# Experts of a macaron block: the hidden tile is made transposed, and W1 comes from a ring fetched tile by tile

## The edit

The product with W1 takes 128 x 128 pieces of W1 as the stationary operand and the transposed rows as the moving one, so the hidden tile comes out transposed, and relu writes what W2's product reads. The four transposes, VectorE's copy and one round of the stagger go. W1 is no longer resident: SyncE fetches the 512 KB of a tile's expert into one of four ring places, for every tile. W2 of all eight experts is loaded once and stays; the scratch has a place of its own, which the ring shares. The relu's tile moves from `osb` to `parts`.

```diff
-        w1s = sb("w1s", [P, E, DC, F])
+        scratch = sb("scratch", [P, TPB * (D + DX) + 4 * S])
...
-        scratch = w2s[:, E - KEPT_OUT:E].rearrange("p e c d -> p (e c d)")
+        w1_ring = scratch[:, 0:4 * DC * F].rearrange("p (r c f) -> p r c f", r=4, c=DC)
...
-            STEPS = TILES + 6
+            STEPS = TILES + 4
...
                         eng.dma_start(xs[:, u, :], xs_dram[ds(row, P), :]).then_inc(q.ld[u], 16)
+                        ge(eng, q.h, i - 3)
+                        apart(eng)
+                        e = eng.value_load(exp_tab[0:1, ds(i, 1)], min_val=0, max_val=E - 1)
+                        eng.dma_start(w1_ring[:, u], w1_rows[ds(e, 1)].rearrange("a p c f -> p (a c) f")
+                                      ).then_inc(q.w1[u], 16)
...
-                eng.wait_ge(s_w, 32 * E if q is x0 else 32 * E + 16 * KEPT_OUT)
+                eng.wait_ge(s_w, 16 * E)
...
-                        for c in range(DC):
-                            mm = nc.tensor.matmul(ps[:, 2 + w, :], xsT[:, w, c * P:(c + 1) * P],
-                                                  w1s[:, ds(e, 1), c:c + 1, :].rearrange("p a b f -> p (a b f)"),
-                                                  start=(c == 0), stop=(c == DC - 1))
+                        eng.wait_ge(q.w1[(u + 3) % 4], turns(i, u, 1))
+                        for j in range(FC):
+                            for c in range(DC):
+                                mm = nc.tensor.matmul(ps[:, 2 + w, j * P:(j + 1) * P],
+                                                      w1_ring[:, (u + 3) % 4, c, j * P:(j + 1) * P],
+                                                      xsT[:, w, c * P:(c + 1) * P],
+                                                      start=(c == 0), stop=(c == DC - 1))
                         mm.then_inc(q.h, 1)
                     if live(i, 2):
+                        e = weights_of(i - 2)
                         w = u % 2
                         ge(eng, q.relu, i - 1)
-                        ge(eng, q.hT, i - 3)
-                        for c in range(FC):
-                            mm = nc.tensor.transpose(ps[:, 4 + w, c * P:(c + 1) * P],
-                                                     hid[:, w, c * P:(c + 1) * P], ident[:])
-                        mm.then_inc(q.hTp, 1)
-                    if live(i, 3):
-                        e = weights_of(i - 3)
-                        w = (u + 1) % 2
-                        ge(eng, q.hT, i - 2)
-                        ge(eng, q.ysb, i - 4)
+                        ge(eng, q.ysb, i - 3)
...
-                        ge(eng, q.hTp, i - 2)
-                        nc.scalar.activation(hid[:, w, :], ps[:, 2 + w, :], ACT.Relu).then_inc(q.relu, 1)
+                        ge(eng, q.y, i - 2)
+                        nc.scalar.activation(hidT[:, w, :], ps[:, 2 + w, :], ACT.Relu).then_inc(q.relu, 1)
...
-                        ge(eng, q.hTp, i - 1)
-                        ge(eng, q.y, i - 3)
-                        nc.vector.tensor_copy(hidT[:, w, :], ps[:, 4 + w, :]).then_inc(q.hT, 1)
...
-                eng.dma_start(w1s[:, g:g + 1], w1_rows[:, g:g + 1]).then_inc(s_w, 16)
                 eng.dma_start(w2s[:, g:g + 1], w2_rows[:, g:g + 1]).then_inc(s_w, 16)
...
-            for e in range(E - KEPT_OUT, E):
-                eng.dma_start(w2s[:, e:e + 1], w2_rows[:, e:e + 1]).then_inc(s_w, 16)
```

More of the change, by code:

```diff
@@ L49, in macaron_kernel @@
     META = 4
-    KEPT_OUT = 5
     ASIDE = 2 + TILES - 2 * T
@@ L116, in macaron_kernel @@
         xs = flat[:, 0:4 * DX].rearrange("p (r d) -> p r d", r=4)
-        hid = flat[:, 4 * DX:4 * DX + 2 * F].rearrange("p (r d) -> p r d", r=2)
-        hidT = osb_flat[:, 0:2 * F].rearrange("p (r d) -> p r d", r=2)
+        hidT = flat[:, 4 * DX:4 * DX + 2 * F].rearrange("p (r d) -> p r d", r=2)
         attn_flat = attn[:].rearrange("p a q n -> p (a q n)")
@@ L235, in __init__ @@
                 self.xT = sem(n + "_rowsT_copied")
+                self.w1 = [sem(f"{n}_w1_loaded{r}") for r in range(4)]
                 self.h = sem(n + "_hidden_made")
                 self.relu = sem(n + "_hidden_relu")
-                self.hTp = sem(n + "_hidden_transposed")
-                self.hT = sem(n + "_hiddenT_copied")
                 self.y = sem(n + "_y_made")
@@ L519, in pads @@
                 eng.dma_start(xs_dram[ds(row, P), :], xs_dram[SPARE:SPARE + P, :]).then_inc(r.pad, 16)
+        w1_rows = w1.rearrange("e (c p) f -> e p c f", p=P)
         def expert_engines(q, r):
-            STEPS = TILES + 6
+            STEPS = TILES + 4
             def steps(eng, body):
@@ L581, in body @@
                     if live(i, 1):
-                        e = weights_of(i - 1)
                         w = (u + 1) % 2
@@ L628, in body @@
                     if live(i, 2):
-                        w = u % 2
-                        ge(eng, q.hTp, i - 1)
-                        ge(eng, q.y, i - 3)
-                        nc.vector.tensor_copy(hidT[:, w, :], ps[:, 4 + w, :]).then_inc(q.hT, 1)
[L633 to L636, removed]
+                        w, v = u % 2, (u + 2) % 4
+                        ge(eng, q.y, i - 1)
+                        ge(eng, q.w, i - 1)
                         if not isinstance(i, int):
-                            eng.wait_ge(q.add[w], (i - u) * 8 + 16 * ((u - 3) // 2))
-                        elif i >= 7:
-                            eng.wait_ge(q.add[w], 16 * ((i - 3) // 2))
+                            eng.wait_ge(q.add[w], (i - u) * 8 + 16 * ((u - 2) // 2))
+                        elif i >= 6:
+                            eng.wait_ge(q.add[w], 16 * ((i - 2) // 2))
                         nc.vector.tensor_scalar(ysb[:, v, :], ps[:, 6 + w, 0:D], wrow[:, v:v + 1], None, ALU.mult
@@ L1356, in _ @@
         def _(eng):
-            w1_rows, w2_rows = (w.rearrange("e (c p) f -> p e c f", p=P) for w in (w1, w2))
+            w2_rows = w2.rearrange("e (c p) f -> p e c f", p=P)
             def rows_in(g):
@@ L1498, in _ @@
             eng.wait_ge(x0.ysb, TILES)
-            for done in (x0.xT, x0.relu, x0.hT):
+            for done in (x0.xT, x0.relu):
                 eng.wait_ge(done, TILES)
```

## The program it belongs to

```python
def ffn(x, Wg, W1, W2):                      # D=256, F=512, E=8, TOP_K=2
    probs = softmax(xt @ Wg)
    topw, topi = top_k(probs, 2)
    topw = topw / sum(topw)
    combine = sum(one_hot(topi, E) * topw)
    h = relu(einsum('nd,edf->enf', xt, W1))
    y = einsum('enf,efd->end', h, W2)
    return einsum('ne,end->nd', combine, y)

x = x + 0.5 * ffn(layernorm(x), ...)
x = x + attention(layernorm(x), ...)         # 16 heads of 16
x = x + 0.5 * ffn(layernorm(x), ...)
```

## The kernel as it stood

| what | value |
|---|---|
| time, median of 3 runs | 1416.57 us (1413.86 to 1420.42) |
| the profiled execution: its time, its span | 1416.5 us, 1414.7 us |
| PE busy | 1259.7 us (89%) |
| PEld, DVE, ACT, POOL busy | 795.2, 763.6, 525.1, 410.1 us |
| the chain that ended last: PE's share | 74%, of it W1 (L587) 18% and W2 (L605) 17% |
| expert stages, about | 122 to 420 us and 1111 to 1412 us |
| 1180 to 1300 us: PE busy, granted clock | 120.00 of 120.00 us, 1.00 |
| 1180 to 1300 us: DMA share, rate | 0.40, 64 GB/s |
| 0 to 35 us (first of 40 slices): DMA share, rate | 9 tenths or more, 328 GB/s |
| addition of a tile to the sum, issue to landing | 3.8 us (median, 1180 to 1300 us) |

### One profiled run, no edit

One profiled execution on the slowest core, in us unless ns is written; L12 is line 12 of the kernel. 1 busy time (PEld: TensorE's weight loads), 2 busy tenths in 40 slices (PEclk: granted clock), 3 DMA queues, 4 the chain that ended last, 5 costly groups with the idle time before them and its releaser, 6 DMA issues.

```text
span 1414.7 us, 22863 instructions
## 1 busy us (share of the span) xinstructions
PE 1259.7 (89%) x5748; PEld 795.2 (56%) x5749; DVE 763.6 (54%) x2220; ACT 525.1 (37%) x1005; POOL 410.1 (29%) x328
## 2 busy tenths in 40 slices
PE   4545999999995999999999999999984699999997
PEld 4543766766663445555554555455433466766665
DVE  6672333333333876777767777778614333333333
ACT  3001222222211175665656565657651122222221
POOL 2776333333331100020303030302021333333333
PEclk9999999999997799999999999999987799999999
DMA  9833444344335845443435344543022334344343
GB/s 328 290 111 101 65 64 65 65 63 67 64 45 102 179 71 106 76 129 69 119 69 129 70 127 76 111 95 79 20 70 79 86 64 67 64 64 66 63 65 41
DMA packets 105526, 130.32 MB, mean 92 GB/s; under 512 B 16368, under 2 KB 78320, under 8 KB 105200
## 3 DMA queue, kind: packets, MB, share of 16 engines
q1 hardware_dynamic: 75968, 90.92, 27.1%
q0 software_dynamic: 27456, 36.46, 15.6%
q10 hardware_dynamic: 2032, 2.12, 0.9%
HBM read 67.45 MB, written 63.87 MB: 93 GB/s over the span
## 4 chain that ended last, share of the span: by engine, by line
PE 74%; DVE 8%; ACT 5%; issue 5%; POOL 5%; DMA 1%; ACTq 1%; SPq 0%; DVEq 0%; POOLq 0%
PE ps L587 18%; PE ps L605 17%; PE ps L873 7%; PE ps L837 7%; PE ps L893 6%; PE ps L596 4%; POOL xs_lists L457 4%; PE ps L738 4%; DVE mx L862 4%; PE ps L578 2%; ACT probs L880 2%; PE ps L939 2%; PE ps L745 2%; PE ps L360 2%; ACT w2s L724 1%
## 5 line engine op out<-in xcount | busy, mean ns | idle before, releaser
L862 DVE TENSOR_REDUCE mx<-ps 128x1 f32<-128x512 f32 x512 | 333.0, 683 | 130.1 <-PE ps L837 128.5
L880 ACT ACTIVATE probs<-ps 128x512 f32<-128x512 f32 x512 | 293.6, 602 | 209.0 <-PE ps L873 202.3
L587 PE MATMUL ps<-w1s,xT 128*128 x576 | 275.7, 602 | 0.3 <-issue 0.3
L605 PE MATMUL ps<-w2s,osb 128*128 x1152 | 272.2, 379 | 0.0
L837 PE MATMUL ps<-kst,qst 128*128 128x512 f32 x512 | 255.3, 509 | 9.0 <-DVE mx L862 5.7
L873 PE MATMUL ps<-qst,kst 128*128 128x512 f32 x512 | 217.3, 427 | 7.1 <-ACT probs L880 6.4
L605 PEld LDWEIGHTS ps<-w2s,osb 128*128 128x128 f32 x1152 | 207.8, 190 | 22.4
L632 DVE COPY osb<-ps 128x512 f32<-128x512 f32 x144 | 99.6, 692 | 212.1 <-PE ps L596 212.1
L673 POOL DMA_INDIRECT out<-attn,tidx x72 | 111.9, 1554 | 194.3 <-DMA out<-attn,tidx 177.6
L673 POOL DMA_INDIRECT x_after_ffn<-attn,tidx x72 | 111.5, 1548 | 183.7 <-DMA x_after_ffn<-attn,tidx 172.7
L618 ACT COPY xT<-ps 128x256 f32<-128x256 f32 x144 | 53.6, 372 | 290.9 <-PE ps L578 290.7
(11 more groups left out here) (150 smaller groups left out, 1065.0 us busy)
## 6 DMA issues: line engine op xcount, KB each, us to landing
parts<-xs_lists SPq DMA_DIRECT2D x144, 130.0 KB, 2.1
qst<-qk_parts SPq DMA_DIRECT2D x96, 128.0 KB, 4.1
kst<-qk_parts SPq DMA_DIRECT2D x90, 128.0 KB, 5.4
qk_parts<-parts SPq DMA_DIRECT2D x28, 256.0 KB
qk_parts<-w2s SPq DMA_DIRECT2D x28, 256.0 KB
w2s<-in_L_ffn_W SPq DMA_DIRECT2D x13, 512.0 KB, 8.3
x<-in_L_attn_X SPq DMA_DIRECT2D x8, 512.0 KB, 5.1
w1s<-in_L_ffn_W SPq DMA_DIRECT2D x8, 512.0 KB, 8.1
```

The costliest lines, as they stand in the source:

```text
L587: mm = nc.tensor.matmul(ps[:, 2 + w, :], xsT[:, w, c * P:(c + 1) * P], w1s[:, ds(e, 1), c:c + 1, :].rearrange("p a b f -> p (a b f)"), sta ...
L605: mm = nc.tensor.matmul(ps[:, 6 + w, 0:D], hidT[:, w, c * P:(c + 1) * P], w2s[:, ds(e, 1), c:c + 1, :].rearrange("p a b f -> p (a b f)"), ...
L862: nc.vector.tensor_reduce(mx[:, U % 2, col:col + 1], ps[:, max_bank(U, s), :], AXX, ALU.max).then_inc(s_red, 1)
L880: nc.scalar.activation(probs[:, (32 * U + s) % PSLOTS, :], ps[:, 4 + s % 2, :], ACT.Exp, scale=LOGIT_SCALE).then_inc(s_exp, 1)
```

## Measured

Faster: a run takes 3.6% less time than it did.

The kernel after takes 1365.99 us (median of 4 runs, 1364.65 to 1366.54), the kernel before 1416.04 us (median of 4 runs). The ratio is 0.9639, 95% interval 0.9616 to 0.9662.

A forecast was written before the change was run, and what follows sets the result against it. TensorE's own work was taken to bound the expert stages, with loads and products fully overlapped and fetches fitting the queues. 1416.6 us less 55 saved plus 3 for crowding gave about 1365 us, range 1343 to 1425.

The forecast's parts named there:

- the main cause: Expert stages: TensorE never pauses, so its own work sets the tile period; removing 0.43 us of hidden transposes shortens it.
- 55 us of saving: Expert stages: period falls from 4.10 to 3.72 us, saving 0.38 us on each of 144 tiles, about 55 us.
- the 3 us allowed for crowding: Whole kernel: 3 us added to the forecast time for crowding.
- W1 would be held by its 16 weight loads: W1 product, each tile: 16 weight loads at 0.111 us hold it at 1.77 us, just above its 1.72 us.
- The fetch of 0.52 MB a tile would fit behind TensorE: DMA queues, each tile: the new fetch costs 1.6 us at 328 GB/s; early requests mostly hide slow landings.
- Its load on the queues: DMA queues, each tile: fetch 1.6 us, output additions 1.16, list rows 0.5, together 3.26 us in 3.72, little to spare.
- The way to slower: DMA queues: W1 2.0 us, additions 1.74 us, 4.24 us a tile, TensorE follows, about 1436 us; chance of slower 0.15.
- Bare first fetch: Start of each expert stage: the first W1 fetch is not hidden and costs about 3 us.
- the shorter pipeline: Expert stages: with the omitted second load of W2, it should return about the 3 us of each first fetch.
- the omitted second load of W2: W2 loading: with the shorter pipeline, leaving it out should return about the 3 us of each first fetch.

## Looking back

### Why the prediction was right, and where a step was not

The time, 1365 us forecast and 1365.99 us measured, and the main cause are right: TensorE's own work sets the period of a tile in the expert stages, and the change takes the hidden transposes out of it. Measured from W1 to W1, the period fell from 4.10 to 3.73 us; forecast was 3.72. Each of the two 72-tile stages became 26.2 us shorter. With the ring kept but the old product and the transposes put back, the period is 4.10 us again and the time 1421.1 us, so the gain is not the memory's. That the time came out within 1 us is in part luck: 55 us of saving were forecast and 53 are 144 times the measured 0.37, of which the two stages showed 52.4, and the 3 us allowed for crowding answered to nothing that was measured.

- *W1 would be held by its 16 weight loads, 0.111 us each, at 1.77 us instead of 1.72.* Right, W1 takes 1.78 us. With 64 instead of 128 columns behind each load in 128 of the 144 tiles the kernel took 1364.8 us, with the same period, so the columns do not hold it. No run changed the size of a load; that the load itself is what costs 0.111 us is argued. The Trainium skill, "TensorE: Matmul & The Clock Gate", section "LDWEIGHTS (loading the stationary operand)", puts a load of P columns at about P / 1.2 ns, 107 ns for 128 columns; an estimate from that figure puts W1 at 1.71 us, and the trace's 0.111 us a load is a little above it.
- *The fetch of 0.52 MB a tile would fit behind TensorE.* Right. Without 136 of the 144 fetches the kernel took 1365.5 us; the two ratios to the kernel before are both 0.9639.
- *Its load on the queues, 3.26 us in 3.72 "with little to spare".* The number came out (the packets' time is 0.85 of what 16 engines have, 3.2 us a tile), by luck: W1 took 1.8 us of it for the forecast 1.6, the additions 0.9 for 1.16. The reading did not. With every piece fetched twice the packets' time reaches 105% of 16 engines, and by adding such shares that kernel should have taken about 1550 us; it took 1412.1. The step that failed is the use of packets' busy time as a sum that must stay below the period. The rate shows the room that the share hid: 211 GB/s in the changed kernel, against 324 GB/s with every piece fetched twice (210 to 390 us), at 4.0 us a tile. The Trainium skill, "Perfetto Trace Analysis", section "Identifying the Most-Contended Engine", says that occupancy misleads for the 16 DMA engines and has one judge by HBM utilization, which is throughput; this case agrees on the occupancy, with its 105%.
- *The way to slower: W1 at 2.0 us of queue time and additions stretched by half, 4.24 us a tile, 1436 us.* It did not come. W1's part of the packets' time is 1.8 us a tile (62.0% of 120 us over 32 tiles, less 0.5 us of list rows). The additions' packet time did not stretch but fell, from 1.16 to 0.90 us a tile. What stretched is the time until an addition lands, 3.8 to 5.4 us. That is the margin which gave out first: additions go two at a time, VectorE already waits for one to land in 17 of 32 tiles of the changed kernel (1120 to 1240 us) without delaying TensorE, and with two fetches a tile (6.3 us to landing) the additions come 4.0 us apart and TensorE follows them.
- *Bare first fetch 3 us a stage, returned by the shorter pipeline and the omitted second load of W2; 3 us for crowding.* The sum was near, its parts were not. TensorE's wait for the second row tile, which is now fetched behind the first W1 piece, grew by 2.4 us in the first stage (0.48 to 2.92 us). The stretch with the omitted load did not get shorter (683.7 to 685.2 us between the stages), and steady crowding cost nothing. With the ring kept and the old product put back the kernel is 3.5 us slower than the one before (medians). In its one trace, 6.9 us longer, 2.0 us of that are in the stages and 4.9 between them; where the latter come from stays open.

### What to carry to other kernels

If a product's output is transposed only to feed the next product, swapping its operands is paid in weight loads: count both the loads (here 16 at 0.111 us, 1.77 us) and the columns (1.72 us as they streamed before) of each product, and take the larger. Operands can stream from HBM for nothing while TensorE sets the pace, as 0.52 MB every 3.73 us did here; but judge the room by GB/s and by how late the transfers land that something waits for, not by the DMA engines' busy share. A resident array that is given up for a ring costs a bare fetch at each stage's start, here about 1 us a stage.

### What the runs showed of the hardware

A pair of weight load (128 columns) and product in float32 came every 0.109 to 0.111 us with 8, 64 or 128 columns behind the load (1.77, 1.74 and 1.78 us for 16). The summed share of the DMA queues exceeded 100% of the 16 engines (84.1% and 21.1%, over 120 us at 337 GB/s). Packet time per byte fell as the queues filled: a second 0.52 MB a tile added 26.5 us of packet time in 120 us ((84.1% - 62.0%) x 120) for 15.3 MB, 0.9 us a piece, where the first took 1.8 us. An addition of a tile landed after 3.8 us at 64 and 71 GB/s, 5.4 us at 211 and 6.3 us at 337.
